# Up projection of a quantised feed-forward layer by Strassen's seven block products in place of eight, behind memory-augmented attention on eight cores

**Profiler page.** How to read it: one execution, slowest core, us unless ns; L and a number is a source line. 1 busy time by engine, 2 the same in 40 slices (tenths; PEclk the granted TensorE clock), 3 DMA queues, 4 the chain that set the end, 5 groups by cost and what they waited for, 6 DMA issues and landing times.

```text
span 1941.8 us, 31399 instructions; the slowest of 8 cores (1932.4 to 1941.8 us)
## 1 busy us (share of the span) xinstructions
PE 1905.0 (98%) x11368; PEld 1033.9 (53%) x11368; DVE 955.0 (49%) x1497; ACT 668.8 (34%) x1113; POOL 97.6 (5%) x162
## 2 busy tenths in 40 slices
PE   6999999999999999999999999999999999999998
PEld 2444447677686776867544444444444444444443
DVE  1334544777776776663444445453465533322222
ACT  1343536777677675665400000000122211110000
POOL 4000000000000000011000000011001000000000
PEclk9999999999999999999999999999999999999999
DMA  9988775777677755446966876675546523261211
GB/s 153 177 184 210 236 236 125 231 215 200 186 187 210 208 167 128 104 119 137 180 161 172 207 160 159 177 174 92 182 154 161 153 44 87 55 197 75 87 44 44
DMA packets 126897, 299.98 MB, mean 154 GB/s; under 512 B 59547, under 2 KB 73756, under 8 KB 111772
## 3 DMA queue, kind: packets, MB, share of 16 engines
q0 software_dynamic: 21728, 121.66, 30.6%
q1 hardware_dynamic: 104876, 175.80, 30.1%
q10 hardware_dynamic: 144, 0.52, 0.1%
HBM read 323.13 MB, written 37.75 MB: 186 GB/s over the span
## 4 chain that ended last, share of the span: by engine, by line
PE 89%; DMA 6%; DVE 2%; ACT 1%; issue 1%; POOL 0%; DVEq 0%; ACTq 0%; SPq 0%; POOLq 0%
PE ps_all L647 23%; PE ps_all L637 12%; PE ps_all L829 11%; PE ps_all L815 10%; PE ps_all L627 10%; PE ps_all L604 5%; PE ps_all L776 5%; DMA swst<-wupB 4%; PE ps_all L699 3%; PE ps_all L732 3%; PE ps_all L716 3%; PE ps_all L580 1%; DVE nmax L1102 1%; DVE swpart L985 1%; PE ps_all L702 1%
## 5 line engine op out<-in xcount | busy, mean ns | idle before, releaser
L647 PE MATMUL ps_all<-membuf,sigT 128*128 128x512 bf16 x2048 | 446.1, 379 | 0.0
L647 PEld LDWEIGHTS ps_all<-membuf,sigT 128*128 128x128 bf16 x2048 | 199.1, 98 | 236.1
L1102 DVE TENSOR_REDUCE nmax<-ps_all 128x1 f32<-128x256 f32 (+7 forms) x128 | 173.8, 1358 | 178.9 <-PE ps_all L702 178.7
L637 PE MATMUL ps_all<-vw,xTb 128*128 128x256 bf16 x2048 | 234.1, 273 | 0.0
L627 PE MATMUL ps_all<-xTb,kw 128*128 128x512 bf16 x1024 | 234.0, 383 | 0.0
L815 PE MATMUL ps_all<-wup,xqT 128*128 128x512 fp8e4 x1024 | 223.0, 381 | 3.9 <-DMA wup<-wup 3.9
L829 PE MATMUL ps_all<-wdn,rqT 128*128 128x512 fp8e4 x1024 | 221.3, 379 | 1.2 <-DMA wdn<-wdn 1.2
L637 PEld LDWEIGHTS ps_all<-vw,xTb 128*128 128x128 bf16 x2048 | 197.5, 98 | 21.9
L604 PE MATMUL ps_all<-xTb,wq 128*128 128x512 bf16 x896 | 198.4, 379 | 0.0
L925 ACT ACTIVATE pp<-ps_all,nmax 128x256 bf16<-128x256 f32 (+7 forms) x128 | 156.3, 1221 | 68.6 <-DVE nmax L1102 67.7
L815 PEld LDWEIGHTS ps_all<-wup,xqT 128*128 128x128 bf16 x1024 | 100.4, 98 | 126.3 <-issue 6.6
(11 more groups left out here) (131 smaller groups left out, 1647.3 us busy)
## 6 DMA issues: line engine op xcount, KB each, us to landing
swst<-wupB SPq DMA_DIRECT2D x64, 512.0 KB, 5.3
swst<-wdnB SPq DMA_DIRECT2D x64, 512.0 KB, 6.5
wstB<-wupB SPq DMA_DIRECT2D x64, 512.0 KB, 5.4
membuf<-memB POOLq DMA_DIRECT2D x32, 1024.0 KB, 16.2
wstA<-wdnB SPq DMA_DIRECT2D x25, 1024.0 KB, 13.9
wq<-wqB POOLq DMA_DIRECT2D x16, 512.0 KB, 49.2
kw<-wkB POOLq DMA_DIRECT2D x8, 1024.0 KB, 11.3
vw<-wvB POOLq DMA_DIRECT2D x8, 1024.0 KB, 11.8
```

The source lines that it names most:

```text
L637: mm = t.matmul(dst[:, 0:256], xTb[:, c0 + dc * CH: c0 + dc * CH + 128], vw[:, dc * 256:(dc + 1) * 256], start=(dc == 0), stop=(dc == NCK ...
L647: mm = t.matmul(dst, sigT[dc][:, ss * 128:(ss + 1) * 128], membuf[i % 5][:, dc * 512:(dc + 1) * 512], start=(dc == 0), stop=(dc == NCK - 1))
L1102: v.tensor_reduce(nmax[:, c:c + 1], scores(step), AX.XY, ALU.max, negate=True).then_inc(mx_v, 1)
```

**Timings so far.**

| | us |
|---|---|
| median of 3 runs | 1944.65 (1943.89 to 1946.14) |
| the profiled execution: its time | 1943.46 |
| its span (slowest core, core 4) | 1941.8 |
| TensorE busy in the span | 1905.0 (98%) |
| VectorE busy | 955.0 (49%) |
| ScalarE busy | 668.8 (34%) |
| up projection on TensorE | 1484.2 to 1711.0 |
| down projection on TensorE | 1711.0 to 1933.3 |
| mean granted TensorE clock, all cores | 0.996 to 0.998 |

**Computes.**

```python
def _act_quant(x, bits=8):
    qb = 127.0
    scale = qb / clip(max(abs(x), axis=-1), 1e-5)
    return clip(round(x * scale), -qb, qb) / scale
def _weight_quant(w):
    s = clip(mean(abs(w)), 1e-5)
    return clip(round(w / s), -1.0, 1.0) * s
def _bitlinear(x, w):
    return einsum('bsi,oi->bso', _act_quant(x), _weight_quant(w))

x = _layernorm(x + attention(x, w_q, w_k, w_v, w_o, gate, memories, memory_norms))
h = _bitlinear(x, w_up)           # per core [1024 tokens, 2048] -> [1024, 4096]
h = square(relu(h))
x = _layernorm(x + _bitlinear(h, w_down))   # [1024, 4096] -> [1024, 2048]
```

**Change tried.** Both operands of the up projection are cut in half along the inner dimension; tokens are paired by blocks (2i, 2i+1) and output columns by chunks (g, 4+g). Each of the 16 groups of 2 by 2 output cells is then made of seven products of 8 matmuls, between sums or differences of quarters, where 4 cells of 16 matmuls stood. The numbers stay whole and in reach of bf16 and fp8. With that go:

- weights: in the retrieval, VectorE reads the ternary quarters back (`quad`), makes five sums or differences of 128x1024 sixteen times, in two buffers, and they are stored (`wsum8`); the up projection loads two plain quarters and five sums for each g, into two slots;
- x: a block's turned rows come in two halves, and GpSimd makes five sums or differences of 128x1024 for each pair of blocks (`x_mixed`), in its one program with the DMA issues;
- results: ScalarE copies three products of a group out of PSUM, and VectorE adds the seven up to four cells in eight additions, then takes four positive parts;
- squares and rounding of a block: the first three blocks in the last three groups, the other five behind them;
- the down projection goes column chunk by column chunk over all eight blocks, with eight residual tiles, loaded once all quantised rows are turned.

```diff
     wup8 = dt("wup8", [8 * 128, NCK * CH], F8, kind="Internal")
+    wsum8 = dt("wsum8", [4 * 128, 5 * 4096], F8, kind="Internal")
     wdn8 = dt("wdn8", [4 * 128, NCI * CH], F8, kind="Internal")
     x2d = dt("x2d", [OWN, D], F32, kind="Internal")
...
+        mix = [tile("mix%d" % i, 128, 7 * 1024, BF16, at * K) for i, at in enumerate((64, 78, 156, 28))]
+        x12 = [tile("x12_0", 128, 1024, BF16, 92 * K), tile("x12_1", 128, 1024, BF16, 170 * K)]
+        x21 = [tile("x21_0", 128, 1024, BF16, 94 * K), tile("x21_1", 128, 1024, BF16, 172 * K)]
+        wmix = [tile("wmix0", 128, 7 * 4096, F8, 128 * K), tile("wmix1", 128, 7 * 4096, F8, 0)]
+        part = [[tile("part%d_%d" % (i, k), 128, CH, F32, at * K) for k, at in enumerate(ats)]
+                for i, ats in enumerate(((208, 210, 174, 92), (58, 60, 62, 94)))]
+        quad = tile("quad", 128, 4 * 1024, F8, 160 * K)
+        sums = [tile("sums%d" % i, 128, 5 * 1024, F8, (164 + 5 * i) * K) for i in range(2)]
+        rmx = sbar
+        st2 = tile("st2", 128, 192, F32, 40 * K)
+        wdn = [tile("wdn%d" % u, 128, NCI * CH, F8, at * K) for u, at in enumerate((96, 112, 42, 0))]
+        rbuf = [tile("r%d" % i, 128, DI, BF16, at * K)
+                for i, at in enumerate((96, 104, 112, 120, 42, 50, 176, 184))]
         sq = [tile("sq0", 128, 1024, F32, 192 * K), tile("sq1", 128, 1024, F32, 196 * K)]
         rq = [tile("rq%d" % i, 128, 1024, BF16, (200 + 2 * i) * K) for i in range(4)]
-        rqT = [tile("rqT%d" % ss, 128, DI, BF16, 8 * K * ss) for ss in range(8)]
-        yd = [tile("yd%d" % i, 128, D, F32, (128 + 8 * i) * K) for i in range(4)]
+        rqT = [tile("rqT%d" % i, 128, DI, BF16, at * K)
+               for i, at in enumerate((128, 136, 144, 64, 72, 80, 156, 32))]
+        yd = [tile("yd%d" % i, 128, D, F32, at * K)
+              for i, at in enumerate((88, 16, 164, 176, 184, 192, 200, 24))]
...
-        WO, UP, DN = 0, 32, 96
+        WO = 0
+        def up_bank(m):
+            return (m + 3) % 8
+        def down_bank(c):
+            return (c + 3) % 8
...
+        def sums_of(n):
+            return (n - 16) // 6 if 16 <= n < 112 and (n - 16) % 6 == 0 else None
...
             g.wait_ge(t_mm, 16)
-            for j in range(6):
-                g.dma_start(wup[j][:], wup8.ap()[j * 128:(j + 1) * 128, :]).then_inc(wu_in[j], 16)
+            def mixed_weights(k):
+                slot = wmix[k % 2]
+                g.dma_start(slot[:, 0:4096], wup8.ap()[k * 128:(k + 1) * 128, 0:4096]).then_inc(wu_in[k], 16)
+                g.dma_start(slot[:, 4096:8192], wup8.ap()[(k + 4) * 128:(k + 5) * 128, 4096:8192]).then_inc(wu_in[k], 16)
+                g.dma_start(slot[:, 8192:28672], wsum8.ap()[k * 128:(k + 1) * 128, :]).then_inc(wu_in[k], 16)
+            g.wait_ge(sums_st[0], 16 * 8)
+            g.wait_ge(sums_st[1], 16 * 8)
+            mixed_weights(0)
             def keep(b):
                 g.wait_ge(x2_s, b + 1)
                 g.dma_start(x2d.ap()[b * 128:(b + 1) * 128, :], yb[b % 2][:]).then_inc(x2_st[b % 2], 16)
+            def x_mixed(i):
+                x11, x22 = mix[i][:, 0:1024], mix[i][:, 1024:2048]
+                x12_, x21_ = x12[i % 2][:], x21[i % 2][:]
+                g.wait_ge(xt_in[0], 32 * (i + 1))
+                g.wait_ge(xt_in[1], 32 * (i + 1))
+                for k, (left, right, op) in enumerate(((x11, x22, ALU.add), (x21_, x22, ALU.add), (x11, x12_, ALU.add),
+                                                       (x21_, x11, ALU.subtract), (x12_, x22, ALU.subtract))):
+                    g.tensor_tensor(mix[i][:, (2 + k) * 1024:(3 + k) * 1024], left, right, op).then_inc(mix_v, 1)
             for b in range(6):
                 keep(b)
                 g.wait_ge(x2_st[b % 2], 16 * (b // 2 + 1))
                 g.wait_ge(mag_s, b + 1)
                 g.dma_start(yb[b % 2][:], x_own.ap()[(b + 2) * 128:(b + 3) * 128, :]).then_inc(xr_in[b % 2], 16)
+                if b in (2, 4):
+                    x_mixed(b // 2 - 1)
             keep(6)
-            g.wait_ge(cell_mm, UP)
-            for j in (6, 7):
-                g.dma_start(wup[j][:], wup8.ap()[j * 128:(j + 1) * 128, :]).then_inc(wu_in[j], 16)
+            x_mixed(2)
+            g.wait_ge(cell_mm, 32)
+            mixed_weights(1)
             keep(7)
-            g.dma_start(wdn[2][:], wdn8.ap()[256:384, :]).then_inc(wd_in[2], 16)
-            g.wait_ge(cell_mm, UP + 32)
-            g.dma_start(wdn[0][:], wdn8.ap()[0:128, :]).then_inc(wd_in[0], 16)
-            g.wait_ge(cell_mm, UP + 48)
-            g.dma_start(wdn[1][:, 0:8192], wdn8.ap()[128:256, 0:8192]).then_inc(wd_in[1], 16)
-            g.wait_ge(cell_mm, DN)
-            g.dma_start(wdn[1][:, 8192:16384], wdn8.ap()[128:256, 8192:16384]).then_inc(wd_in[1], 16)
+            x_mixed(3)
+            g.wait_ge(u_mm, 28)
+            mixed_weights(2)
+            g.wait_ge(u_mm, 56)
+            mixed_weights(3)
+            def residual(ss):
+                g.dma_start(yd[ss][:], x2d.ap()[ss * 128:(ss + 1) * 128, :]).then_inc(x2_in[ss], 16)
+            def down_half(u, half):
+                c0, c1 = 8192 * half, 8192 * half + 8192
+                g.dma_start(wdn[u][:, c0:c1], wdn8.ap()[u * 128:(u + 1) * 128, c0:c1]).then_inc(wd_in[u], 16)
+            g.wait_ge(sq_s, 4)
+            down_half(0, 0)
+            g.wait_ge(sq_s, 8)
+            down_half(0, 1)
             g.wait_ge(x2_st[0], 64)
             g.wait_ge(x2_st[1], 64)
-            g.dma_start(yd[0][:], x2d.ap()[0:128, :]).then_inc(x2_in[0], 16)
-            g.dma_start(wdn[3][:], wdn8.ap()[384:512, :]).then_inc(wd_in[3], 16)
-            for ss in range(1, 8):
-                if ss >= 4:
-                    g.wait_ge(out_st[ss % 4], 16)
-                g.dma_start(yd[ss % 4][:], x2d.ap()[ss * 128:(ss + 1) * 128, :]).then_inc(x2_in[ss % 4], 16)
+            g.wait_ge(u_mm, 7 * 16)
+            g.wait_ge(blk_v, 16)
+            g.wait_ge(rt_in[3], 16 * 5)
+            g.wait_ge(sq_s, 16)
+            down_half(1, 0)
+            g.wait_ge(rt_in[3], 16 * 7)
+            down_half(1, 1)
+            for k in range(4):
+                g.wait_ge(rt_in[k], 16 * 8)
+            for ss in (0, 1, 2, 3, 4, 5, 6, 7):
+                residual(ss)
+            down_half(2, 0)
+            down_half(2, 1)
+            down_half(3, 0)
+            down_half(3, 1)
...
             sy.wait_ge(ac_mm, CELL["o", 63, 0] + 1)
-            fetch_a(0)
-            fetch_a(1)
-            for i in range(NA):
+            def store_a(i):
                 kept, given, row, col = piece(NH // 2 + i)
                 sy.wait_ge(ta_v, i + 1)
                 sy.dma_start(kept.ap()[row * 128:(row + 1) * 128, col:col + 2048], toutA[i % 2][:]
@@ -536,12 +592,52 @@
                 if i + 2 < NA:
                     fetch_a(i + 2)
+            def fetch_quad(k):
+                g_, q = divmod(k, 4)
+                for at, (j, c0) in enumerate(((g_, 0), (g_, 4096), (g_ + 4, 0), (g_ + 4, 4096))):
+                    sy.dma_start(quad[:, at * 1024:(at + 1) * 1024],
+                                 wup8.ap()[j * 128:(j + 1) * 128, c0 + q * 1024:c0 + (q + 1) * 1024]
+                                 ).then_inc(quad_in, 16)
+            def store_sums(k):
+                g_, q = divmod(k, 4)
+                sy.wait_ge(sums_v, k + 1)
+                dst = wsum8.ap()[g_ * 128:(g_ + 1) * 128, :].rearrange("p (o c) -> p o c", o=5)
+                sy.dma_start(dst[:, :, q * 1024:(q + 1) * 1024], sums[k % 2][:].rearrange("p (o c) -> p o c", o=5)
+                             ).then_inc(sums_st[k % 2], 16)
+                if k + 1 < 16:
+                    fetch_quad(k + 1)
+            sy.wait_ge(wb_st[0], 16 * (NH // 2))
+            sy.wait_ge(wb_st[1], 16 * (NH // 2))
+            fetch_a(0)
+            fetch_a(1)
+            fetch_quad(0)
+            for n in range(R_EARLY, 128):
+                for i in range(pieces_a(n), pieces_a(n + 1)):
+                    store_a(i)
+                if sums_of(n) is not None:
+                    store_sums(sums_of(n))
             sy.wait_ge(wa_st[0], 16 * ((NA + 1) // 2))
+            def x_turned(dst, b, half):
+                sy.dma_start_transpose(dst.rearrange("p (s c) -> p s c", c=128),
+                                       xq[b % 2][:, half * 1024:(half + 1) * 1024]).then_inc(xt_in[b % 2], 16)
             for b in range(8):
+                i = b // 2
                 sy.wait_ge(xq_v, b + 1)
-                sy.dma_start_transpose(xqT[:, b * D:(b + 1) * D].rearrange("p (s c) -> p s c", c=128), xq[b % 2][:]
-                                       ).then_inc(xt_in[b % 2], 16)
+                if i >= 2:
+                    sy.wait_ge(mix_v, 5 * (i - 1))
+                if i == 3:
+                    sy.wait_ge(cell_mm, 32)
+                if b % 2 == 0:
+                    x_turned(mix[i][:, 0:1024], b, 0)
+                    x_turned(x12[i % 2][:], b, 1)
+                else:
```

(236 more changed lines are left out.)

**Outcome.** New time over old: 1.0289, so slower.

| | before | after |
|---|---|---|
| median, all executions | 1944.65 us | 2168.57 us (1995.4 to 2218.5, five timed) |
| executions compared | 1941.7 to 1947.8 us | 1995.4 and 2006.9 us |
| core 0: span | 1939.0 us | 1990.7 us |

The change made the kernel slower: by a ratio of 1.0289 (95% interval 1.0243 to 1.0336), some 56 us.

What follows compares the result with a forecast made beforehand. TensorE was taken to bound both projections. Group 3 starts near 1544 after 23 us lost, 13 groups take 159 us to 1703, down projection 222, tail 9: span near 1937, time 1939 us, 8 in 10 between 1927 and 1957.

Steps and rivals of the forecast that it cites:

- The saving: Up projection: 1024 - 896 = 128 fewer matmuls, 27.9 us, all on the path; its 3.9 us weight wait goes too.
- The retrieval has room: Retrieval: room for eighty VectorE operations of about 1.2 us (busy 35 of 70 us); DMA at 0.75 carries the traffic.
- The clock: Up projection: the slower clock after the stalls costs 1 us.
- The hand-over: Output to up projection: VectorE behind, GpSimd's five sums 11 us in x's chain; group 3 near 1544, not 1521: 23 us lost.
- Turning the last rows: Hand-over: transposing the last block's x rows, after their rounding expected at 1526, takes some 7 us more.
- The last groups: End of the up projection: VectorE's squares and rounding cost about 2 us.
- the way to the slow side: Retrieval DMA saturates, GpSimd's sums delay residual loads; hand-over loses 40 us, not 23: 1957 us; slower overall given 0.27.

Runs made afterwards that it cites:

- all three repairs: The changed kernel with two quarter buffers, x sums on VectorE and the second weight slot requested after the last transposes: 1943.2 and 1946.4 us, beside 1946.6 before.

**Why the prediction was wrong.**

The forecast was 5 us faster; the kernel became 56 us slower. The main cause lies ahead of both projections: in the retrieval VectorE had to sum quarters of the ternary weights, with one buffer for them, and stood 83.6 us for its reload. Added alone to the kernel before, these sums made it slower by 1.6%, 31 us, and with a second buffer for the quarters the changed kernel lost 22 us of its excess. The rest was lost at the hand-over to the up projection, inside it and at the start of the down projection: on core 0 these stretches, from which the change was to take 28 us, grew by 20.

1. **The saving was right, but for a few us.** It was put at 128 matmuls of 0.218 us, 27.9 us. TensorE's busy time for these products on core 0 fell from 222.7 to 202.7 us after the change, to 199.2 us with the x sums moved to VectorE, and to 197.7 us with all three repairs, 25.0 us less than before. The rest stayed in slower matmuls: their mean was 390, 386 and 383 ns, against 381 before. With the x sums on VectorE the up projection took 207.9 us against 226.7 before, with 8.9 us of waits still in it. So seven products in place of eight do pay on TensorE.

2. **"The retrieval has room" is the step that failed most.** It added busy times: VectorE 35 of 70 us, and 98 us of new work over 350. That sum was right (1.23 us an operation; VectorE rose to 46 to 50 of 70), and with two buffers TensorE was busy 69.6 of 70 us under the same load. What it left out is the loop of the one buffer: 6.6 us of sums, four DMA issues (2.8 us in one turn, 8.3 in another), and 12 to 20 us to landing, against 21 us between two sums. That landing is slow in this stage could be read from the trace of the kernel before: its 1 MB loads there took 14.6 us in the median. VectorE works in order, so its wait for the quarters held back the additions that empty PSUM; TensorE then waited 20.8 us. The retrieval grew by 31.0 us on core 0.

3. **The clock was sized too low.** One microsecond was put down for it. In the retrieval, 31.0 - 20.8 = 10 us are not waits: the granted clock fell to 0.95 in two stretches of 70 us, after waits of some microseconds, and matmuls of 634 ns (the 1.2 GHz level) stand beside those of 379 ns (the 2.4 GHz level). In the up projection 896 matmuls at 0.218 us are 195 us, the waits inside it 30 us, and 232.7 us were taken: 7 us more.

4. **The hand-over was seen, but not what holds it.** That VectorE is behind when eight short products fill the banks was right. That GpSimd's sums would take about 11 us for a pair of blocks came out, 5 x 2.1 = 10.4 us, by luck: it was the middle between GpSimd as fast as VectorE (7 us) and half as fast (14 us), and in fact VectorE takes 0.68 us for such a sum, 3.4 us for five, and GpSimd three times that. Counting them only as a link of the chain that x must pass was wrong. While they ran, VectorE's rounding of x (128x2048, f32 to bf16, both in SBUF) took 11.2 us in two blocks and 5.4 us in a third, against 1.23 us. With the sums on VectorE all eight took 1.23 us and the kernel was 37 us faster than with them on GpSimd. The held rounding also kept VectorE from the last block's moments, so that ScalarE, which works in order too, copied the first products out of PSUM late, and TensorE waited 6.0 us for that. The Trainium skill, GPSIMD Engine Reference, section 8, Key points, says that GpSimd shares its SBUF interfaces with VectorE and contends with VectorE instructions in a 2-port mode or with two SBUF inputs. The trace agrees for two SBUF inputs: an addition of two f32 tiles in SBUF that met the sums took 7.12 us in place of 0.69, and additions with a PSUM operand kept their 0.69 us. It agrees for the rounding if that ran in such a mode; that is not shown, but it took 1.23 us for 2048 columns where VectorE's maximum over 2048 columns took 2.29 us.

5. **Turning the last rows was taken at 7 us and took 16.5.** A transpose of the last block but one stood 23.5 us in its queue behind 3.6 MB of weights that GpSimd had just requested, and the last block's two stood behind it for 10.3 us after their rows were rounded. When the weights were requested after the transposes, none took over 4.0 us, the last rows were turned in 5.1 us and TensorE's wait there fell from 14.3 to 4.5 us. Counted from the last output matmul, the last rows were rounded at 50 us (predicted 42), turned at 67 (predicted 49), and the up projection's fourth group of products, which needs their sums, began at 78 (predicted 60).

6. **The last groups were worth more than 2 us.** With rounding and scales VectorE needs 15.3 us for a group (1735.2 to 1750.6 us) of which TensorE's part is 12.2 us; it finished the last one at 1762.8 us, and the down projection, which may make one cell ahead of it, waited 6.5 us, and 2.2 us more for a residual. The down projection and the end took 241.2 us against 231.0.

The prediction named saturated DMA and delayed residual loads as the way to the slow side, with 40 us lost at the hand-over in place of 23, at 1957 us (17 us more than 1939 are 1956). The size came true: group four at 78 us, where three groups without a stall take 37, is 41 us lost. The way was another: on core 0 GpSimd was idle 4.8 us or more ahead of every residual load it issued, so its sums delayed none of them, and VectorE waited 8.3 us in all for residuals there, against 20.9 before. The DMA share of the retrieval did rise, to 0.91, but under an even higher share, 0.98, TensorE lost little once the loop was broken. Most of the cost of being late was in waiting in order, not in bandwidth.

What stays open: the 5 to 7 us in the retrieval with two buffers (with all three repairs up to 16 us on one core), and how the gain of moving the x sums splits between the held rounding, GpSimd's slower sums and the earlier load of weights. With all three repairs the kernel took 1943 and 1946 us, as before the change: some 20 us gained in the up projection, of which 5 go in the retrieval and 8 in the down projection, and the remaining few are within what executions differ by.

**What to carry to other kernels.**

When work is added to an engine that is half idle, add up the loop of each new buffer, load issue, landing under the load of that stage, use, and compare it with the time between uses; busy shares don't show it, and in an engine that works in order such a wait stops all that stands behind it. Before giving elementwise work to GpSimd, look at which VectorE operations would run beside it: the rounding of a whole block within SBUF and an addition of two tiles in SBUF were held until GpSimd was done; additions with an operand in PSUM, and the positive part taken from SBUF with a maximum beside it, were not. And a saving on TensorE counts only as far as the other engines keep up with a shorter step: halving a product's length halves the time that eight PSUM banks can cover.

**What the runs showed of the hardware.**

- VectorE's f32 to bf16 rounding of 128x2048 in SBUF was held for the whole of five GpSimd sums (11.18 us against 1.23), not only for the one that was running. So was an f32 addition of two 128x512 tiles in SBUF (7.12 us against 0.69). An addition of 128x512 with a PSUM operand was not slowed (0.69 us), nor was the positive part of a 128x512 tile in SBUF with its maximum taken along (0.69 us), nor the maximum over a block of 128x2048 that ran into the start of the sums (2.29 us).
- GpSimd's sum of two bf16 tiles of 128x1024 took 2.11 us, VectorE's 0.68 us. The Trainium skill, GPSIMD Engine Reference, section 3.1, has 4497 ns for an f32 addition of 2048 columns; half of it, an estimate of 2.25 us for 1024, is near the 2.11 us of the trace.
- VectorE's sum of two fp8 tiles of 128x1024 took 1.23 us, nearly twice the 0.68 us of bf16.
- A transposing DMA of half a block took 1.3 us of its queue in the median, and 23.5 us behind 3.6 MB of plain loads that another queue had requested just before; with these loads requested later the longest took 4.0 us.
